# Matrices made time-major by column tiles, the scan as a tree in time order, late moments on GpSimd, b2 from an on-chip copy

## The edit

The stationary operand of the matrices becomes a 32-column piece of W_m and the moving one the transposed x, so that each sequence's matrices land on their own 32 partitions with time along the row; `transpose_M`, `take_MT` and the per-step copy go. The floor under the squared norm, one number per step and sequence, is spread over the heads by ScalarE and transposed by TensorE. The scan becomes a tree: products of pairs, of fours, and so on to runs of 64 steps, then states carried down the tree. VectorE normalises six of the eight tiles instead of three. The moments of tiles 4 to 7, and mean squares of tiles 2 to 7, are worked out on GpSimd. b2 is loaded once into SBUF, and added from there. The written-out orders of all engines change with it.

```diff
-        DVE_XN, ACT_XN = (0, 1, 2), (3, 4, 5, 6, 7)
+        DVE_XN, ACT_XN = (0, 1, 2, 3, 4, 5), (6, 7)
...
+            sp.dma_start(b2_sb[:, :, :], b2.rearrange("(a b d) -> a b d", a=1, b=1).broadcast_to([P, G, D])
+                         ).then_inc(b2_loaded, 16)
...
-                pool.dma_start(x_sb[:, j], b2.rearrange("(a b d) -> a b d", a=1, b=1).broadcast_to([P, G, D]),
-                               accum_op=ALU.add).then_inc(b2_added[j], 16)
+                pool.wait_ge(b2_loaded, 16)
+                pool.dma_start(x_sb[:, j], b2_sb[:, :, :], accum_op=ALU.add).then_inc(b2_added[j], 16)
...
+            def late_moments():
+                pool.wait_ge(bn_done, G * NJ)
+                js = LN_RUNS[3]
+                even, odd = stats[:, js, :, 1], stats[:, js, :, 4]
+                nc.gpsimd.tensor_tensor(late_total[:, :, :], even, odd, ALU.add).then_inc(late_step, 1)
...
+                nc.gpsimd.tensor_scalar(late_sum[:, :, :], late_var[:, :, :], LN_EPS, None, ALU.add).then_inc(late_ready, 1)
...
-            def squares(j):
...
-                nc.scalar.activation(sq[:, j % 2], psM[:, j % 2], ACT.Square).then_inc(sq_ready, 1)
-
-            def take_MT(j):
...
+            def floors(run):
+                js = FLOOR_RUNS[run]
+                act.wait_ge(ms_ready, run + 1)
+                nc.scalar.activation(floor_rep[:, js], ms_b[:, js].unsqueeze(3).broadcast_to([P, js.stop - js.start, G, K]),
+                                     ACT.Identity, bias=RMS_EPS * NORM_FLOOR * NORM_FLOOR,
+                                     scale=NORM_FLOOR * NORM_FLOOR).then_inc(floor_ready, 1)
+
+            def squares(b):
...
+                nc.scalar.activation(sq[:, :, :], psM[:, :, :].rearrange("p r (a t) -> p (r a) t", a=2),
+                                     ACT.Square).then_inc(sq_ready, 1)
...
+            def transpose_floors(b):
...
+                for half in range(NT):
+                    mm = nc.tensor.transpose(psT[:, floor_bank(b), half * P:(half + 1) * P],
+                                             floor_rep[:, NT * b + half].rearrange("p g k -> p (g k)"), ident[:, :])
...
-            def matrices(j):
...
-                for g in range(G):
-                    mm = nc.tensor.matmul(psM[:, j % 2, g * P:(g + 1) * P], xT[:, j % 4, g * P:(g + 1) * P],
-                                          wmT[:, :], start=True, stop=True)
+            def matrices(b):
...
+                pe.wait_ge(xT_ready, NT * (b + 1))
...
+                for a in range(IJ):
+                    for g in range(G):
+                        mm = nc.tensor.matmul(psM[g * K:(g + 1) * K, a // 2, (a % 2) * T:(a % 2 + 1) * T],
+                                              wmT[:, a * K:(a + 1) * K], xT[:, b % 2, g, :], start=True, stop=True,
+                                              skip_group_check=True)
...
-            def transpose_M(j):
-                pe.wait_ge(mn_ready, j + 1)
-                for a in range(IJ):
-                    mm = nc.tensor.transpose(psM[:, j % 2, a * P:(a + 1) * P], Mn[:, j % 2, a], ident[:, :])
-                mm.then_inc(mt_done, 1)
...
+                    pe.wait_ge(nsq_ready, NB)
                 if j == 4 and 0 in blocks:
-                    pe.wait_ge(mt_ready, 2 * NJ)
+                    pe.wait_ge(mt_ready, NB)
...
             ffn_out(4)
-            ffn_in(6, (2, 3))
-            ffn_out(5, (0, 1))
-            ffn_in(7, (0, 1))
-            ffn_out(5, (2,))
+            ffn_out(5)
             project(0)
-            ffn_out(5, (3,))
             project(1)
-            ffn_in(7, (2,))
-            ffn_out(6, (0, 1))
-            ffn_in(7, (3,))
-            ffn_out(6, (2, 3))
-            ffn_out(7, (0,))
+            ffn_out(6)
+            ffn_out(7)
             project(2)
-            ffn_out(7, (1, 2, 3))
             project(3)
...
+            def normalise_M(b):
+                dve.wait_ge(winv_ready, b + 1)
+                nc.vector.tensor_tensor(MT[:, b // BQ, :, (b % BQ) * T:(b % BQ + 1) * T],
+                                        psM[:, :, :].rearrange("p r (a t) -> p (r a) t", a=2),
+                                        winv[:, :].unsqueeze(1).broadcast_to([P, IJ, T]), ALU.mult).then_inc(mt_ready, 1)
...
+            def pair_products(q, n, lanes):
+                size = lanes.stop - lanes.start
+                pr = PR[:, q, :, :, :, 0:size]
+                both = level(q, n)[:, :, 2 * lanes.start:2 * lanes.stop]
+                later = both[:, :, 1::2].rearrange("p (i k) n -> p i k n", i=2)
+                earlier = both[:, :, 0::2].rearrange("p (k c) n -> p k c n", k=2)
                 for k in range(2):
                     done = counted("seg", seg_step, nc.vector.tensor_tensor(
+                        pr[:, k], later[:, :, k].unsqueeze(2).broadcast_to([P, 2, 2, size]),
+                        earlier[:, k].unsqueeze(1).broadcast_to([P, 2, 2, size]), ALU.mult))
                     yield
...
+                for n in range(2, TOP):
+                    done = yield from pair_products(q, n, slice(0, TQ >> (n + 1)))
...
+                for n in range(blocks - 1):
+                    yield from carry(q, slice((n + 1) * block, TQ, T), level(q, TOP)[:, :, n::blocks],
+                                     slice(n * block, TQ, T))
...
+                for n in range(TOP - 1, 0, -1):
+                    yield from carry(q, slice(1 << n, TQ, 2 << n), level(q, n)[:, :, 0::2], slice(0, TQ, 2 << n))
+                done = counted("seg", seg_step, nc.vector.tensor_tensor(
+                    HP[:, :, :, :], level(q, 0)[:, :, 0::2].rearrange("p (i k) n -> p i k n", i=2),
+                    h[:, q, :, 0:TQ:2].unsqueeze(1).broadcast_to([P, 2, 2, TQ // 2]), ALU.mult))
...
+                    nc.vector.tensor_tensor(h[:, q, :, b * T + 1:(b + 1) * T:2], HP[:, :, 0, ts], HP[:, :, 1, ts],
                                             ALU.add).then_inc(h_ready, 1)
```

More of the change, by code:

```diff
@@ L34, in block_kernel @@
     CH = G * P
-    L = 8
-    CT = P // L
+    TOP = 6
     NQ = 2
@@ L39, in block_kernel @@
     JQ = NJ // NQ
[L40 to L43, removed]
+    TQ = BQ * T
+    NX = 5
+    assert (P, G, NJ, D, NT, T) == (128, 4, 8, 128, 2, 256) and K * G == P
     x_v = x.rearrange("(g b) (h p) d -> b h p g d", g=G, p=P)
@@ L78, in block_kernel @@
         ms_b = sb("ms_b", [P, NJ, G])
-        floor = sb("floor", [P, NJ, G])
-        late_v = sb("late_v", [P, 5, JQ * G])
+        floor_rep = sb("floor_rep", [P, NJ, G, K])
+        late_total, late_apart, late_within, late_between, late_within2, late_between2, late_var, late_sum = (
+            sb(f"late_{n}", [P, JQ, G]) for n in ("total", "apart", "within", "between", "within2", "between2", "var", "sum"))
         lv = sb("lv", [P, 4, JQ * G])
[L82 to L91, removed]
+        xT = sb("xT", [P, 2, G, T])
         xT_hi = sb("xT_hi", [P, NX, CH], F32R)
@@ L94, in block_kernel @@
         g_sb = sb("g_sb", [P, HC, NJ, CH])
[L97 to L106, removed]
+        sq = sb("sq", [P, IJ, T])
+        sq2 = sb("sq2", [P, 2, T])
+        nsq = sb("nsq", [P, T])
+        ra = sb("ra", [P, T])
+        rb = sb("rb", [P, T])
+        winv = sb("winv", [P, T])
+        MT = sb("MT", [P, NQ, IJ, TQ])
+        TREE = sb("TREE", [P, NQ, IJ, TQ])
+        PR = sb("PR", [P, NQ, 2, 2, 2, T // 2])
+        HP = sb("HP", [P, 2, 2, TQ // 2])
+        HL = sb("HL", [P, NQ, 2, 2, BQ])
+        h = sb("h", [P, NQ, 2, TQ + 1])
         psT = ctx.enter_context(nc.psum_tensor("psT", [P, 2, CH], F32))
@@ L153, in f_bank, with t_bank, floor_bank @@
             return psO[:, c - 2] if j == 0 and c >= 2 else psF[:, c % 2]
+        def t_bank(j):
+            return (j + j // 2) % 2
+        def floor_bank(b):
+            return b % 2
         def o_cols(j, r):
@@ L207, in _ @@
                                     ALU.subtract).then_inc(w1_ready, 1)
+            mean_squares(1, mv[:, 2:4, :, 1])
             add_b2(0)
             add_b2(1)
+            late_moments()
+            mean_squares(2, late_var[:, :, :])
             add_b2(2)
@@ L278, in _ @@
             std_dev(0)
+            round_w1()
             std_dev(1)
+            floors(0)
             hi_part(0)
-            round_w1()
             take_xT(0)
@@ L284, in _ @@
             take_xT(1)
+            std_dev(2)
             squares(0)
-            std_dev(2)
-            squares(1)
[L288 to L306, removed]
+            gelus(0)
+            gelus(1, (0, 1))
+            hi_part(2)
+            take_xT(2)
+            gelus(1, (2,))
+            hi_part(3)
+            floors(1)
+            gelus(1, (3,))
+            take_xT(3)
+            gelus(2, (0, 1))
+            normalise_x(6)
+            squares(1)
+            gelus(2, (2,))
+            floors(2)
+            gelus(2, (3,))
             hi_part(4)
+            gelus(3, (0, 1))
             take_xT(4)
             hi_part(5)
-            gelus(2, (2, 3))
             take_xT(5)
```

(298 more changed lines are left out.)

221 lines of the change are left out of this document (84 added, 137 removed).

## What the kernel has to compute

```python
xn = layernorm(x)                                   # eps 1e-5
# recurrent branch, on xn
M = (rms_norm(xn) @ W_m.T).reshape(B, T, 32, 2, 2)  # a 2x2 matrix per step and head
M = M / maximum(sqrt(sum(M * M)), 1e-6)
S[:, t] = M[:, t] @ M[:, t-1] @ ... @ M[:, 0]       # prefix products over time
h = (S @ v_vec).reshape(B, T, 64)
a = xn + out_scale * (h @ W_proj.T)
# feed-forward branch, on xn: 128 -> 512 -> 128
f = gelu(xn @ w1 + b1) @ w2 + b2
out = x + a + f
```

## The kernel as it stood

| | us |
|---|---|
| median of 3 runs (lowest, highest) | 93.36 (93.31, 93.44) |
| the profiled execution, its own time | 93.23 |
| its span | 91.4 |
| TensorE busy (share of the span) | 81.9 (90%) |
| VectorE busy | 77.9 (85%) |
| ScalarE busy | 49.0 (54%) |
| GpSimd busy | 20.1 (22%) |

### Its profile

The page is one execution under the profiler, slowest core; times in us unless marked ns, Lnnn a source line. Parts: engine busy times, 40 slices in busy tenths (PEclk is TensorE's granted clock), DMA queues, the critical chain, the costliest instruction groups (busy, mean ns, idle before and its releaser), DMA issues.

```text
span 91.4 us, 1662 instructions
## 1 busy us (share of the span) xinstructions
PE 81.9 (90%) x568; PEld 71.9 (79%) x568; DVE 77.9 (85%) x237; ACT 49.0 (54%) x98; POOL 20.1 (22%) x24
## 2 busy tenths in 40 slices
PE   3997998799999999995999999999999799999900
PEld 3993885696987989983899989999988679979700
DVE  0499999999799989999999998999999989996050
ACT  4116889998899999989946346601460012200000
POOL 5000961401801201703500530170030300000000
PEclk9999999999999999999999999999999999999999
DMA  0999967452233247369556566336734599004825
GB/s 13 289 269 297 293 82 45 33 44 36 38 49 45 38 72 120 46 98 177 76 76 97 58 54 90 57 44 80 101 45 69 94 180 278 1 0 120 225 66 164
DMA packets 15591, 9.27 MB, mean 101 GB/s; under 512 B 1120, under 2 KB 14432, under 8 KB 15584
## 3 DMA queue, kind: packets, MB, share of 16 engines
q0 software_dynamic: 5376, 4.20, 35.3%
q1 hardware_dynamic: 9936, 4.86, 20.2%
q10 hardware_dynamic: 272, 0.13, 0.5%
HBM read 4.98 MB, written 2.10 MB: 77 GB/s over the span
## 4 chain that ended last, share of the span: by engine, by line
DVE 38%; PE 31%; ACT 12%; issue 6%; DMA 5%; SPq 2%; DVEq 1%; ACTq 0%
PE psO L398 10%; DVE PR L675 8%; DVE ST L680 5%; ACT xn L237 5%; DMA x_sb<-in_L_attn_x_dram 5%; PE psM L355 5%; ACT g_sb L274 3%; DVE h L709 3%; DVE MT L703 3%; PE psF L375 2%; PE psT L412 2%; PE psO L412 2%; PE psM L412 2%; PE psF L379 2%; DVE CP L647 2%
## 5 line engine op out<-in xcount | busy, mean ns | idle before, releaser
L274 ACT ACTIVATE g_sb<-psF,b_sb 128x512 f32<-128x512 f32 x30 | 20.0, 690 | 19.7 <-PE psF L379 19.6
L398 PEld LDWEIGHTS psO<-w_sb,g_sb 128*128 128x128 f32 x128 | 15.7, 191 | 1.2 <-issue 0.5
L201 POOL DMA_DIRECT2D x_sb<-xn x8 | 7.0, 877 | 42.3 <-DMA x_sb<-in_L_ffn_b_dram 42.3
L398 PE MATMUL psO<-w_sb,g_sb 128*128 128x128 f32 x128 | 16.2, 276 | 0.0
L375 PE MATMUL psF<-xT_hi,w_hi 128*128 128x512 f32 x30 | 13.9, 464 | 0.1
L196 POOL DMA_DIRECT2D x_sb<-in_L_ffn_b_dram x8 | 12.4, 1610 | 2.7 <-DVE xn L543 2.7
L379 PE MATMUL psF<-xT_lo,w_hi 128*128 128x512 f32 x30 | 11.8, 395 | 0.0
L376 PE MATMUL psF<-xT_hi,w_lo 128*128 128x512 f32 x30 | 11.8, 393 | 0.0
L520 DVE BATCH_NORM_STATS2 stats<-x_sb 128x6 f32<-128x128 f32 x32 | 7.1, 277 | 3.7 <-DMA x_sb<-in_L_attn_x_dram 3.6
L675 DVE TENSOR_TENSOR PR<-MT,ST 128x512 f32<-128x512 f32 x14 | 9.6, 686 | 0.1
L355 PEld LDWEIGHTS psM<-wmT,xT 128*128 128x128 f32 x64 | 7.7, 191 | 0.9 <-ACT xT L251 0.4
(11 more groups left out here) (78 smaller groups left out, 132.9 us busy)
## 6 DMA issues: line engine op xcount, KB each, us to landing
x_sb<-in_L_ffn_b_dram POOLq DMA_DIRECT2D x8, 256.0 KB, 15.2
x_sb<-xn POOLq DMA_DIRECT2D x8, 256.0 KB, 9.2
out_dram<-x_sb SPq DMA_DIRECT2D x16, 128.0 KB, 2.0
x_sb<-in_L_attn_x_dram SPq DMA_DIRECT2D x7, 256.0 KB, 5.0
w_sb<-in_L_ffn_w_dram SPq DMA_DIRECT2D x2, 256.0 KB, 4.6
x_sb<-in_L_attn_x_dram SPq DMA_DIRECT2D x1, 128.0 KB, 2.8
x_sb<-in_L_attn_x_dram ACTq DMA_DIRECT2D x1, 128.0 KB, 3.1
wp_bd<-in_L_attn_W_proj_dram SPq DMA_DIRECT2D x4, 32.0 KB, 8.1
```

The lines of the kernel that those rows point to most:

```text
L201: pool.dma_start(x_sb[:, j], xn[:, j], accum_op=ALU.add).then_inc(xn_added[j], 16)
L274: nc.scalar.activation(g_sb[:, c, j], f_bank(j, c), ACT.Gelu, bias=b1_sb[:, c:c + 1]).then_inc(gelu_ready, 1)
L398: nc.tensor.matmul(o_cols(j, g // 2)[:, (g % 2) * D:(g % 2 + 1) * D], g_sb[:, c, j, g * P:(g + 1) * P], w2_sb[:, c], start=first, stop=Fal ...
```

## A guess before measuring

TensorE (busy 90%) and VectorE (85%) were taken as near their limit; TensorE would allow 2.6 us less, VectorE about 1.4. The prediction took 1.3 us off, giving 92.1 us, 8 in 10 between 90.0 and 94.6.

## Measured

Slower: a run takes 1.8% more time than it did.

| | before | after |
|---|---|---|
| median, us (lowest, highest) | 93.35 (93.31, 93.44), 4 runs | 95.11 (94.66, 95.41), 4 runs |
| ratio after / before, 95% interval | | 1.0178 (1.0153 to 1.0203) |
| profiled execution, its time / its span | 93.23 / 91.4 | 95.14 / 93.4 |
| last product of TensorE ends, from there to the end of the span | 86.9, 4.5 | 87.5, 5.9 |

The change made the kernel 1.8% slower. The page of the kernel after: busy us with shares and instruction counts, then busy tenths in 40 slices of 2.3 us, and the granted clock.

The account below looks back on a forecast made before the run.

Parts of the forecast that it names:

- TensorE gets 2.6 us less to do: TensorE: 32 transposes go (about 3.5 us), eight floor transposes come (0.9 us), matrices stay at 8.2 us.
- VectorE's work stays the same: VectorE: tree 33 us for scan 34.5, copies of 1.28 go, xn pieces add 4.0, moments and floors leave 2.2; net zero.
- the last h at 81.9 us: End of VectorE's scan: net work unchanged, so the last h is ready where it was, at 81.9 us.
- the last projection's end at 85.5: TensorE's end: the last two batches' projections, 2 x 1.98 us, end at about 85.5 us instead of 86.9.
- the strongest way to be slower: VectorE work before the release of the matrices' banks holds TensorE up before the fifth output tile: 94 us; slower overall 0.25.
- The other way: Matrices on TensorE: column tiles overlap only in pairs, adding about 7 us to TensorE: 98 us; slower overall 0.25.

Follow-up runs that it names:

- the fill: Changed kernel plus nine throw-away 128-column multiplies in three early TensorE gaps: 94.01 us alone; 89.85 us with late_moments also moved ahead of the additions of b2.

## Review

### Why the prediction was wrong

**Forecast: TensorE gets 2.6 us less to do. Right, and more than that.** Sixteen multiplies of 256 columns per batch take 1.86 to 1.94 us at full clock. Eight full multiplies of 128 columns take 1.78 us in a row, so by estimate the sixteen would take 7.1 us one after the other. Four column tiles do run side by side, and the 32 transposes are gone. The Trainium skill (TensorEngine Tiling (Array Packing), section Tiling Modes) says that a 128x32 tiling gives four tiles that operate independently; the trace agrees, with a factor of 3.7 by that estimate. Up to its last product TensorE was busy for 81.5 us before and for 77.3 us with the new instructions at full clock (measured with the early order of before put back and the moments moved ahead), 4.1 us less.

**Forecast: VectorE's work stays the same. Right in the main, with one price off.** Its busy time fell from 77.9 to 76.0 us, while the sum over its rows rose from 85.9 to 86.7. The tree costs 34.6 us by its rows, not 33: products and sums that read or write h with a stride take up to 1.6 times the usual duration (1.09 us against 0.69 for 512 elements).

**Forecast: the last h at 81.9 us, the last projection's end at 85.5. Wrong; this is the step that failed.** It added up durations per engine and took over the idle time of the kernel before. (Its sum is also 0.4 us short: two projections of 1.98 us after 81.9 end at 85.9.) Measured were 84.6 and 87.5 us. The new order had two stalls that no sum of durations contains:

- The main cause is the b2 part: b2 is loaded once into SBUF, and GpSimd adds it from there. The load was issued at 8.2 us and took 11.6 us to land. On GpSimd the two additions that wait for it stood ahead of the late moments, which have nothing to do with b2. VectorE waited 5.6 us for the moments, and held the second matrices until 29.9 us. With b2 taken from DRAM again and nothing reordered the wait was 1.2 us and the ratio to the kernel before fell from 1.018 to 0.997, with TensorE's clock as low as in the kernel after. With the moments moved ahead of the additions and nothing else changed, the wait was 0.4 us, the second matrices started at 26.8 us and the ratio was 0.990; part of that is the clock, which fell for a shorter time in four of the five executions behind this ratio.
- The second cause is the early order. ScalarE's rounding of w1, put ahead of a standard deviation, waited 1.5 us for w1's load, and VectorE put other work ahead of the second half of the first tile. TensorE was busy for only 2.3 of the 5 us from 7 to 12, and its granted clock was 1.2 GHz from 10.1 to 16.9 us. It was busy for 5.7 us of that stretch; half of this, 2.8 us, is an estimate of what the clock cost. The Trainium skill (TensorE: Matmul & The Clock Gate, section Part 1: The HAM clock gate) says that there are two rates, half and full, and that idleness brings the lower one. The trace agrees on the levels, 0.50 and 1.00; TensorE's longest pause between 7 us and the fall was only 1.2 us.

The two hide each other. Nine throw-away multiplies in the early gaps kept the clock up there, but TensorE then only waited longer for VectorE: the ratio fell by 1.3 points. Together with the moved moments it fell by 5.6 points, to 0.962 (89.85 us). With the early order of before put back instead of the throw-away multiplies it was 0.956 (89.7 us). So the direction of the forecast was sound and its size too small: without the stalls the change brings 3.5 us, not 1.3. The forecast had the last h at 81.9 us; it is ready at 80.1 with the fill and at 78.9 with the early order, and the last projection ends at 83.0 and 81.8 instead of 85.5. With the early order TensorE works 4.1 us less up to there and is idle for 2.4 us (counted from 2 us), against 3.5 before; in the kernel after it is idle for 4.7.

**Forecast: the strongest way to be slower is VectorE work placed before the release of the matrices' banks, 94 us.** Near, but for another reason and at another place. It was placed at the fifth output tile, whose products start near 60 us in the kernel before, and blamed on the amount of work. In the trace it is the second batch of matrices at 29.9 us, and it is a wait: VectorE was idle for all of 20 to 24 us. The other way, column tiles that overlap only in pairs, did not happen.

**Not forecast: the end.** From the last product to the end of the span it takes 5.9 us instead of 4.5, which is 1.4 of the 2.0 us by which the span grew. The last two projections now come together, as forecast, but that also leaves twelve stores to issue after 84 us where seven were left. Most of the 1.4 us may be chance: one store issue took 1.45 us instead of the usual 0.49 in the profiled execution, and in the two profiles with the new order of stores and no such issue the end took 4.9 and 5.0 us. With every second store on ScalarE's queue the kernel took 94.39 us, with a spread of 2 us: what a second queue saves isn't settled.

### What to carry to other kernels

For every wait that a change adds to an engine that works in order, list what stands behind it in the queue and who waits for that; here a load that saved GpSimd some issue time held up a short computation, and through it VectorE and TensorE. Don't price a new order by sums of durations alone: the idle time of the old kernel isn't inherited. When two losses sit one behind the other, mending either alone shows less than it is worth (1.3 and 2.8 points here), so test them together as well (5.6).

### What the runs showed that was not expected

- A load of 256 KB that repeats a row of 512 bytes in every partition took 11.6 us to land. Between 12 and 20 us, while it was under way, the core's DMA engines moved 30 GB/s in all; tiles of x of the same size landed in 4.9 us. Loads issued behind it were late too: the 64 KB of out_scale took 12.3 us, and 4.5 us without the load of b2. Why it is slow wasn't tested.
- Small operations on GpSimd (128x16 elements) start about 0.2 us apart when they don't depend on each other and take 0.22 to 0.32 us each when they do; the whole chain of eight took 2.0 us.
- A multiply on a 32-column tile has a weight load of 110 ns, against 192 ns for a full 128x128 one (medians at full clock).
